# Context projections in 128-row and 64-row pieces, and a new order of the first steps, in a cross-attention and feed-forward block

## What was changed

The context and the weights of keys and values are laid out as one chunk of 128 rows and one of 64; of the chunk of 64, two copies (or, for the key weights, the two halves of the columns) fill the upper and the lower half of the partitions. The first context comes in two loads. Keys and values go to two banks each, and the products of 64 rows for the two banks use different halves of the array's rows. ScalarE copies the first x transpose before the first keys, and issues the two stack copies of the first half of the high query part itself. The second queries are projected in halves behind steps 0 and 1, the second values behind step 2, and VectorE makes the low part of the second queries after the maxima of step 2 and not of step 1. VectorE aggregates the second x's statistics after one low query part, and GpSimd's second `rstd` comes after its memsets.

```diff
--- before.py
+++ after.py
@@ -28,7 +28,7 @@
 NT = N // P
 TILES = NB * NT
 DK = D // P
-CP = C // DK
+CR = C - P
 FT = FF // P
 PAIRS = H // 2
 QUADS = H // 4
@@ -38,7 +38,7 @@
 SLOTS = HALF // HD
 AUGS = 4
 VW = 32
-assert CP * DK == C and SLOTS == 4 and D == DK * P
+assert CR == HALF and SLOTS == 4 and D == DK * P
 EPS = 1e-5
 SC = float(HD) ** -0.5
 HS = 1.0 / 16.0
@@ -74,8 +74,9 @@
         table_out = sb("table_out", [P, NT], F32)
         ones16 = sb("ones16", [P, 1], F16)
         bo_bc = sb("bo_bc", [P, D], F32)
-        ctx_f = per_batch(sb, "ctx_f", [CP, DK, N], F32)
-        w_f = {n: sb(f"w{n}_f", [rows, DK, D], F32) for n, rows in (("q", P), ("k", CP), ("v", CP), ("o", P))}
+        ctx_f = per_batch(sb, "ctx_f", [P, 2, N], F32)
+        w_f = {n: sb(f"w{n}_f", [P, 2, D], F32) for n in ("q", "v", "o")}
+        wk_f = sb("wk_f", [P, 3, P], F32)
         xt = per_batch(sb, "xt", [P, DK, N], F32)


@@ -131,9 +132,9 @@
             return banks[:, i]

         XT_BANK = (7, 7)
-        KP_BANK = ((3, 5), (3, 3))
+        KP_BANK = ((3, 5), (2, 3))
         QP_BANK = ((2, 4), (4, 4))
-        VP_BANK = (6, 6)
+        VP_BANK = (5, 6)
         BRIDGE_BANK = 6
         MAX_BANK = (0, 1)
         SCORE_BANK = (2, 4)
@@ -155,6 +156,7 @@


         x_loaded, ctx_loaded = per_batch(sem, "x_loaded"), per_batch(sem, "ctx_loaded")
+        ctx_rest_loaded = sem("ctx_rest_loaded")
         w_loaded = {n: sem(f"w{n}_loaded") for n in ("q", "k", "v", "o")}
         bo_loaded = sem("bo_loaded")
         w16_loaded = [sem(f"w16_loaded{n}") for n in range(3)]
@@ -241,7 +243,8 @@
             sp.wait_ge(keys_blank, NB)
             sp.wait_ge(queries_blank, NB)
             stack_keys(0, slice(0, 1), 1, k_half)
-            stack_queries(0, slice(0, 1), 1, q_half)
+            sp.wait_ge(q_lo, 1)
+            place(sp, q_stack[0], q_l[0], 2, q_half, slice(0, 1))
             stack_keys(0, slice(1, DK), DK, k_stacked[0])
             stack_queries(0, slice(1, DK), DK, q_stacked[0])
             stack_keys(1, slice(0, DK), DK + 1, k_stacked[1])
@@ -315,9 +318,9 @@
             pool.wait_ge(pads_ready, 1)
             nc.gpsimd.memset(v_pad[:, :, :, HD:HD + 1], 1.0).then_inc(pads_ready, 1)
             rstd_of(0)
-            rstd_of(1)
             for padded in neg_max:
                 nc.gpsimd.memset(padded[:], 0.0).then_inc(pads_ready, 1)
+            rstd_of(1)
             pool.wait_ge(q_stacked[0], 16 * 3)
             load_weights([w[:] for w in w16], w16_loaded, 16, q_stacked[1])
             pool.wait_ge(bo_loaded, 16)
@@ -398,8 +401,7 @@

             def second_k_low():
                 dve.wait_ge(k_hi, DK + 1)
-                low(k_l[1][:].rearrange("p c t -> p (c t)"), bank(KP_BANK[1][0]), k_h[1][:].rearrange("p c t -> p (c t)"),
-                    1.0, k_lo)
+                low(k_l[1][:], banks[:, KP_BANK[1][0]:KP_BANK[1][1] + 1, 0:N], k_h[1][:], 1.0, k_lo)

             def second_q_low():
                 dve.wait_ge(q_hi, DK + 1)
@@ -516,8 +518,10 @@
             k_low(0, 0)
             k_low(0, 1)
             dve.wait_ge(x_loaded[1], 16)
-            stats_of(1, 1)
+            for t in range(NT):
+                tile_stats(1, 1, t)
             q_low(0, 0)
+            aggregate(1)
             q_low(0, 1)
             normalise(1, 1)
             second_k_low()
@@ -530,7 +534,7 @@
                     if s == weigh_step(n, NT - 1) + 1:
                         copy_pv(n)
                 reduce_max(s)
-                if s == 1:
+                if s == 2:
                     second_q_low()
             largest_down()
             first_residual()
@@ -582,8 +586,8 @@
                 nc.scalar.activation(q_h[b][:, c, :], projected(QP_BANK[b], c), ACT.Copy, scale=SC).then_inc(q_hi, 1)

             def second_k_high():
-                act.wait_ge(k_ready, DK + 1)
-                nc.scalar.activation(k_h[1][:].rearrange("p c t -> p (c t)"), bank(KP_BANK[1][0]), ACT.Copy).then_inc(k_hi, 1)
+                act.wait_ge(k_ready, NB * DK)
+                nc.scalar.activation(k_h[1][:], banks[:, KP_BANK[1][0]:KP_BANK[1][1] + 1, 0:N], ACT.Copy).then_inc(k_hi, 1)

             def second_q_high():
                 act.wait_ge(q_ready, DK + 1)
@@ -592,8 +596,9 @@

             def v_copy(b):
                 act.wait_ge(v_ready, b + 1)
+                first, last = VP_BANK
                 nc.scalar.activation(v_pad[:, NT * b:NT * (b + 1), :, 0:HD],
-                                     bank(VP_BANK[b]).rearrange("p (t h d) -> p t h d", t=NT, h=H),
+                                     banks[:, first:last + 1, 0:D].rearrange("p t (h d) -> p t h d", h=H),
                                      ACT.Copy).then_inc(v_copied, 1)

             def copy_max(s):
@@ -638,21 +643,26 @@
                 act.wait_ge(hid_done, FT * b + f + 1)
                 nc.scalar.activation(hid_h[b][:, f, :], hid_f[b][:, f, :], ACT.Copy).then_inc(hid_hi, 1)

-            act.dma_start(ctx_f[0][:], ctx_t[0]).then_inc(ctx_loaded[0], 16)
-            act.dma_start(w_f["k"][:], wk).then_inc(w_loaded["k"], 16)
+            act.dma_start(ctx_f[0][:, 0, :], ctx_t[0][:, 0, :]).then_inc(ctx_loaded[0], 16)
+            act.dma_start(wk_f[:], wk).then_inc(w_loaded["k"], 16)
+            act.dma_start(ctx_f[0][:, 1, :], ctx_t[0][:, 1, :]).then_inc(ctx_rest_loaded, 16)
             act.dma_start(ctx_f[1][:], ctx_t[1]).then_inc(ctx_loaded[1], 16)
             act.wait_ge(consts_ready, 4)
             nc.scalar.activation(table_out[:], eps[:], ACT.Exp)
             nc.scalar.activation(ident16[:], ident[:], ACT.Copy).then_inc(ident16_ready, 1)
+            copy_xt(0)
             k_high(0, 0)
-            copy_xt(0)
             k_high(0, 1)
             q_high(0, 0)
+            act.wait_ge(queries_blank, NB)
+            act.wait_ge(q_hi, 1)
+            for r in (1, 3):
+                place(act, q_stack[0], q_h[0], r, q_half, slice(0, 1))
             q_high(0, 1)
             second_k_high()
+            copy_xt(1)
             act.wait_ge(pads_ready, 2)
             v_copy(0)
-            copy_xt(1)

             for s in range(END):
                 if s == OUT_STEP + 1:
@@ -718,27 +728,40 @@
                 if b == 0 or c == DK - 1:
                     last.then_inc(q_ready, 1)

-            def project_k(b, c):
+            def keys_wait(b):
                 pe.wait_ge(ctx_loaded[b], 16)
                 pe.wait_ge(w_loaded["k"], 16)
                 if b == 1:
                     pe.wait_ge(k_lo, DK)
-                for k in range(DK):
-                    last = nc.tensor.matmul(projected(KP_BANK[b], c), w_f["k"][:, k, P * c:P * (c + 1)], ctx_f[b][:, k, :],
-                                            start=(k == 0), stop=(k == DK - 1))
-                if b == 0 or c == DK - 1:
-                    last.then_inc(k_ready, 1)
-
-            def project_v(b):
+
+            def keys_whole(b, c):
+
+                nc.tensor.matmul(bank(KP_BANK[b][c])[:, 0:N], wk_f[:, c, :], ctx_f[b][:, 0, :], start=True, stop=False)
+
+            def keys_rest(b):
+
+                for c in range(DK):
+                    nc.tensor.matmul(bank(KP_BANK[b][c])[:, 0:N], wk_f[half(c), 2, :], ctx_f[b][half(c), 1, :],
+                                     start=False, stop=True).then_inc(k_ready, 1)
+
+            def values_wait(b):
                 pe.wait_ge(ctx_loaded[b], 16)
                 pe.wait_ge(w_loaded["v"], 16)
                 if b == 1:
                     pe.wait_ge(v_copied, 1)
+
+            def values_rest(b, starts):
+
                 for t in range(NT):
-                    for k in range(DK):
-                        last = nc.tensor.matmul(bank(VP_BANK[b])[:, D * t:D * (t + 1)], ctx_f[b][:, k, P * t:P * (t + 1)],
-                                                w_f["v"][:, k, :], start=(k == 0), stop=(k == DK - 1))
-                last.then_inc(v_ready, 1)
+                    nc.tensor.matmul(bank(VP_BANK[t])[:, 0:D], ctx_f[b][half(t), 1, P * t:P * (t + 1)],
+                                     w_f["v"][half(t), 1, :], start=starts[t], stop=not starts[t])
+
+            def values_whole(b, t, start):
+
+                last = nc.tensor.matmul(bank(VP_BANK[t])[:, 0:D], ctx_f[b][:, 0, P * t:P * (t + 1)],
+                                        w_f["v"][:, 0, :], start=start, stop=not start)
+                if t == NT - 1:
+                    last.then_inc(v_ready, 1)

             def max_ready(s, e):

@@ -783,6 +806,7 @@
                     pe.wait_ge(k_lo, DK + 1)
                 elif s == 1:
                     pe.wait_ge(q_lo, DK + 1)
+                    pe.wait_ge(v_copied, NB)
                 else:
                     pe.wait_ge(pair_exp, s - 1)

@@ -919,15 +943,24 @@
             pe.wait_ge(consts_ready, 4)
             for n in range(WARM_UPS):
                 nc.tensor.matmul(bank(BRIDGE_BANK)[:, 0:P], ident[:], ident[:], start=True, stop=True)
-            project_k(0, 0)
+            keys_wait(0)
```

(41 more changed lines are left out.)

## The program it belongs to

```python
Q = _split_heads(layernorm(x) @ Wq)
K = _split_heads(context @ Wk)          # contracts over 192
V = _split_heads(context @ Wv)          # contracts over 192
scores = jnp.einsum('bhnd,bhmd->bhnm', Q, K) * SCALE
attn = jax.nn.softmax(scores, axis=-1)
out = jnp.einsum('bhnm,bhmd->bhnd', attn, V)
x = x + out.transpose(0, 2, 1, 3).reshape(b, n, h * d) @ Wo + bo
gate, up = layernorm(x) @ wg.T, layernorm(x) @ wu.T   # int weights / 127
x = x + (silu(gate) * up) @ wd.T
```

## Where the time went without the edit

| | before |
|---|---|
| time, median of 3 runs | 79.3 us (79.14 to 79.46) |
| the profiled execution: its time, its span | 78.83 us, 76.8 us |
| spans of the 8 cores | 76.4 to 76.8 us |
| TensorE busy (matmul) | 67.3 us (88%) |
| VectorE busy | 50.9 us (66%) |
| ScalarE busy | 40.3 us (52%) |
| GpSimd busy | 28.8 us (37%) |

### Profiler output for the unedited kernel

One profiled execution on the slowest core, in us unless ns is written; L12 is line 12 of the kernel. 1 busy time (PEld: TensorE's weight loads), 2 busy tenths in 40 slices (PEclk: granted clock), 3 DMA queues, 4 the chain that ended last, 5 costly groups with the idle time before them and its releaser, 6 DMA issues.

```text
span 76.8 us, 1568 instructions; the slowest of 8 cores (76.4 to 76.8 us)
## 1 busy us (share of the span) xinstructions
PE 67.3 (88%) x587; PEld 45.5 (59%) x587; DVE 50.9 (66%) x114; ACT 40.3 (52%) x80; POOL 28.8 (37%) x39
## 2 busy tenths in 40 slices
PE   1999999979968999999998999979999699999700
PEld 1998878846723434335444553539888378988200
DVE  4425458652889888988999969454566962685710
ACT  0800352350447987888778857694634182456200
POOL 5933006302200009999999943000033654000000
PEclk9999999999999999999999999999999999999999
DMA  0699983334379600599200000000000000040022
GB/s 0 201 237 272 245 124 100 101 98 135 127 34 156 218 10 0 35 163 196 29 0 0 13 0 0 0 0 0 9 0 0 0 0 0 0 137 9 0 74 72
DMA packets 5672, 5.36 MB, mean 70 GB/s; under 512 B 544, under 2 KB 4768, under 8 KB 5664
## 3 DMA queue, kind: packets, MB, share of 16 engines
q1 hardware_dynamic: 4000, 3.48, 16.5%
q0 software_dynamic: 1328, 1.18, 12.5%
q10 hardware_dynamic: 336, 0.59, 2.9%
HBM read 4.33 MB, written 0.52 MB: 63 GB/s over the span
## 4 chain that ended last, share of the span: by engine, by line
PE 65%; DVE 17%; ACT 6%; issue 4%; POOL 2%; DVEq 0%; POOLq 0%; ACTq 0%
PE banks L899 11%; PE banks L921 8%; PE banks L758 7%; PE banks L830 7%; PE banks L913 6%; DVE neg_max L422 5%; PE banks L716 5%; PE banks L727 5%; PE banks L739 5%; PE banks L869 3%; PE banks L772 3%; DVE largest L438 2%; DVE xn L382 2%; DVE stats L357 2%; PE banks L775 1%
## 5 line engine op out<-in xcount | busy, mean ns | idle before, releaser
L422 DVE TENSOR_REDUCE neg_max<-banks 128x2 f16<-128x512 f32 x32 | 20.5, 690 | 4.3 <-PE banks L758 4.1
L610 ACT ACTIVATE probs<-banks 128x1024 f32<-128x1024 f32 x16 | 16.3, 1019 | 0.5 <-PE banks L792 0.5
L758 PE MATMUL banks<-k_stack,q_stack 64*128 64x256 f16 x64 | 10.6, 273 | 1.6 <-DVE neg_max L422 1.0
L792 PE MATMUL banks<-q_aug,k_stack 64*128 64x256 f16 x64 | 10.6, 274 | 0.0
L604 ACT ACTIVATE q_aug<-banks 128x256 f16<-128x256 f32 x16 | 6.1, 384 | 8.2 <-PE banks L775 8.1
L899 PE MATMUL banks<-xt_h,w 128*128 128x256 f16 x48 | 9.2, 273 | 0.5 <-DVE xt_l L464 0.5
L830 PE MATMUL banks<-probs,v_pad 128*32 128x256 f32 x128 | 9.2, 387 | 0.0
L899 PE MATMUL banks<-xt_l,w 128*128 128x256 f16 x48 | 9.2, 273 | 0.0
L758 PEld LDWEIGHTS banks<-k_stack,q_stack 64*128 64x128 f16 x64 | 3.4, 94 | 9.0 <-DVE neg_max L422 7.2
L635 ACT ACTIVATE probs<-banks 128x256 f32<-128x256 f32 x12 | 4.6, 381 | 6.1 <-PE banks L899 5.5
L496 DVE SCALAR_TENSOR_TENSOR probs<-banks,probs 128x256 f32<-128x256 f32 x12 | 5.0, 419 | 4.1 <-ACT probs L635 4.0
(11 more groups left out here) (80 smaller groups left out, 109.6 us busy)
## 6 DMA issues: line engine op xcount, KB each, us to landing
x<-in_x SPq DMA_DIRECT2D x2, 256.0 KB, 5.9
out<-x SPq DMA_DIRECT2D x4, 128.0 KB, 2.3
ctx_f<-in_ctx_t ACTq DMA_DIRECT2D x2, 192.0 KB, 6.2
w<-in_wg POOLq DMA_DIRECT2D x1, 384.0 KB, 7.3
w<-in_wu POOLq DMA_DIRECT2D x1, 384.0 KB, 6.6
w<-in_wd POOLq DMA_DIRECT2D x1, 384.0 KB, 8.4
wq_f<-in_wq SPq DMA_DIRECT2D x1, 256.0 KB, 6.1
wo_f<-in_wo SPq DMA_DIRECT2D x1, 256.0 KB, 8.1
```

Source lines behind the costliest of these rows:

```text
L422: nc.vector.tensor_reduce(neg_max[s % NEG_MAXES][:, :, HALF * e], bank(MAX_BANK[e]).rearrange("q (h k) -> q h k", h=NT), AXX, ALU.max, neg ...
L610: nc.scalar.activation(probs[b][:, p].rearrange("k e j q -> k e (j q)"), banks[:, first:first + 2, :], ACT.Exp).then_inc(pair_exp, 1)
L758: last = nc.tensor.matmul(bank(MAX_BANK[e])[:, N * h:N * (h + 1)], q_stack[b][half(e), column(b, p), P * h:P * (h + 1)], k_stack[b][half(e ...
L792: last = nc.tensor.matmul(bank(SCORE_BANK[s % 2] + e)[:, N * k:N * (k + 1)], k_stack[b][half(e), column(b, p), P * k:P * (k + 1)], q_aug[s ...
```

## Forecast, written ahead of the run

TensorE was taken to bound the stretch before and early in the loop, TensorE and VectorE together the later steps. 0.25 + 0.95 + 0.85 - 0.65 = 1.4 us gained gave 77.9 us, 77.1 to 79.0 eight times in ten.

## On the chip

Change in run time: -1.4%.

The changed kernel takes 78.22 us, the median of 4 runs (78.07 to 78.53), against 79.3 us before: a ratio of 0.9864, 95% interval 0.9836 to 0.9892. That is 1.08 us less.

The account below looks back on a forecast made before the run.

Parts of the forecast that it names:

- the spreading: Attention loop: second queries halved over steps 0 and 1, second values in step 2; 0.95 and 0.85 us gained, 0.65 given back.
- A projection: Context projections: two whole and two 64-row products, the latter sharing one slot; each falls by about 0.45 us, to 1.3.
- Before the first scores: Ahead of step 0: most of the projections' saving lost in waits on VectorE and GpSimd; first scores gain perhaps 0.25 us.
- The cap at step 8: Second query stack frees GpSimd at 28.70 us, step 8 needs it at 29.72; only 1 to 1.5 us can pass.

## Looking back

### Why the prediction was right, and where its steps failed

The forecast was 77.9 us, and 78.22 us was measured: the direction and nearly the size were right. Several of the steps that led there were not, and that the sum came so near is in part luck: it had 0.20 us too little ahead of the first scores and 0.50 us too much in the loop.

**The main cause.** The gain of 1.08 us comes from the new order ahead of the attention loop (one key product and not two ahead of the first x transposes, a value product behind the second ones, x copies first on ScalarE) together with the shorter context projections, and needs both. With the new order alone, on 96-row products, the kernel took 78.96 us against 79.29. With the new layout alone, in the old order, it took 80.26 us against 79.23, slower. With both, and the spreading over steps 0 to 2 taken out again, it took 78.2 us, as fast as the whole change at 78.22. By stages, from the end of the warm-up products to the first scores it was 7.81 us before and is 7.36; the order alone makes it 7.95 and the layout alone 8.69 (0.32 of that a wait for VectorE that its new banks bring), so this 0.45 us is the shorter projections', in an order that puts the 64-row pieces side by side. The loop is 0.65 us shorter, and 0.54 of that the order alone brings on 96-row products: the second queries no longer wait for ScalarE's copy of the x transposes.

**The spreading was put at 0.95 + 0.85 gained and 0.65 given back.** This was half of the second queries moved from step 0 of the attention loop to step 1, and the second values from step 1 to step 2. The gains came as forecast (0.94 and 0.87 us in the first two intervals), but 0.78 and 0.37 us were given back in the next two, 1.15 and not 0.65. And what was left of the gains was not the spreading's. Put back whole, the second queries and values left the loop 0.02 us longer. What the loop had really lost was a wait of 0.47 us of the second queries for ScalarE's copy of the second x transposes. In the kernel before, those transposes stood right in front of the first scores and the copy stood behind the value copy. The prediction read the queries' place in the chain and not the wait in front of them. Swapping the two copies alone took away only 0.11 us of the loop (79.13 us measured against 79.29, not clear of the noise), as the copy still had to wait for the transposes; with a value product between the transposes and the scores the whole wait went, and the first interval fell from 3.12 to 2.58 us, on short and long products alike. The value product there was not moved by itself, without the rest of the order. The spreading alone, with the wait left in, was worth 0.28 us by stages (79.0 us against 79.23, not clear of its interval). The remaining 0.09 us of the loop's gain is the shorter second values.

**A projection was said to fall by 0.45 us.** The two 64-row products do share one slot, as forecast: with both in the same half of the rows the pair took 1.06 us and in different halves 0.63. What was left out is the price of going to 64 rows and back: about 0.1 us on the way there (0.52 against 0.43 us from a 128-row product to the next) and about 0.2 on the way back. In the loop the projection fell by 0.09 us only. A page of the Trainium skill, "TensorEngine Tiling (Array Packing)", section "Key Properties", says that different tiles of the array work independently and that changing the tiling mode drains TensorE; the runs agree with both, with 0.43 us saved by the overlap and 0.2 to 0.3 us paid per pair between 128-row products.

**Before the first scores 0.25 us was forecast; it was 0.45 us.** Waits of the second transposes for VectorE and GpSimd were to take most of what the shorter projections save there. In the same order the shorter projections took this stretch from 7.95 to 7.36 us, so 0.59 us for three of them; the waits took little of it. In the changed kernel TensorE waited about 0.2 us in front of the second transposes: with the first 64-row value pair made 0.43 us longer, the first scores came only 0.23 us later.

**The cap at step 8 did not bind.** The second query stack was forecast to hold step 8 once the loop had moved by 1 to 1.5 us. Its last part was issued at 21.62 us, 0.25 later than before, yet freed GpSimd at 27.41 and not at 28.70 us, 1.8 us ahead of step 8 (29.22), and the intervals around step 8 are those of before (1.53 and 1.54 us). The price of the cap was read from one core: in the kernel before GpSimd was freed at 28.70 us on the slowest core and already at 26.93 on another.

Some things stay open. ScalarE's own issue of two query stack copies was not tried by itself. In the trace after, its two issues (0.61 us each) lie on the chain that ended last, between the two halves of the high query part. What they hold up there is no more than TensorE's wait of about 0.2 us in front of the second transposes, but whether they help is not known. The other parts of the new order (the first context in two loads, VectorE's and GpSimd's order) were not tried by themselves either. And the drift of the start from core to core, by when the warm-up ends and loads land, is as large as the effect and was only set aside.

### What to carry to other kernels

When a projection stands in front of a loop step, look at what its first product waits for before moving it: here a copy that came too late cost 0.54 us, and with that gone, spreading the work was worth 0.02. Small row pieces pay only in pairs in different halves of the array, and little even then between 128-row products (0.09 us for the projection in the loop, 0.59 for the three ahead of it, where two pairs stand side by side); a single one of 64 rows is dearer than one of 96 (0.62 against 0.43 us). And a change of several parts should be tried in halves from both sides, as here the layout alone lost 1.0 us and the order alone won 0.33, while both won 1.08.

### What the runs showed of the hardware that was not expected

A product of 256 columns in 4-byte floats took 0.43 us with 96 or 128 rows, 0.62 us with 64 rows alone between 128-row ones, 0.63 for two of 64 rows in different halves, and 1.06 for two in the same half. So one 64-row product costs about 0.2 us more than its 0.43 when a 128-row product follows, and a second one in the other half comes free; two pairs in a row save part of the 0.2 us (0.54 from pair to pair).

A DMA's landing is no constant of its size: the last part of the second query stack (128 KB) landed 7.0 us after its issue before and 5.5 us after, on the slowest core of each execution.
